# Narrower windows, a longer spread of the first product, and moved work at two seams of a graph network kernel

## The diff under test

- The window of quad q is q + q // 4 + 3 columns instead of q + 10 (3 instead of 10 at quad 0, 41 in both at quad 31), with the same rule in the rows that find the window's base.
- The parts of h are spread over quads 2 to 30 instead of 2 to 28, by new weights.
- The low one-hots of quads 25 and 30 go from ScalarE to VectorE.
- The fourth `attention_columns` goes from behind quad 31 to between the turned blocks 0 and 2; the four fills ahead of block 1 go.
- Block 1 waits for fewer h tiles; ScalarE copies tile 6 between the left casts and tile 7 behind them, and the diffusion step waits for tile 7 only at its last row.
- In the tail ScalarE scales the sums of head 6, which VectorE multiplied; the column statistics come behind head 5's combination; output tile 7 is sent ahead of tile 6.

```diff
--- before.py
+++ after.py
@@ -42,16 +42,16 @@
 NC = GROUP // P
 QC = 4
 NQ = E // (QC * P)
-WIN0 = 10
-KEYS = NT * (NQ - 1 + WIN0)
+WIN0 = 3
+KEYS = NT * (NQ - 1 + (NQ - 1) // 4 + WIN0)
 RING = 5
 LOOK = 3
 H_FROM = 2
-H_TO = 29
+H_TO = 31
 LO_TURN = 16
 WARM = (9, 3, 6, 3)
-FILL_FROM, FILL = 29, (1, 4, 6)
-COLUMNS_AT = {28: (0,), 29: (1,), 30: (2,), 31: (3,)}
+FILL_FROM, FILL = 29, (1, 6)
+COLUMNS_AT = {28: (0,), 29: (1,), 30: (2,)}
 H_BANKS = (2, 3, 4, 5, 2, 3, 4, 5)
 XT_NODES = ((0, P), (P, HALF), (HALF, N))
 ZERO_ACT, ZERO_POOL = 5, 6
@@ -62,7 +62,7 @@
 CT_FIRST = 3
 EVICTED = (1, 2, 0, 3, 4, 5, 6, 7)
 LOW_AFTER = 2
-MORE_ACT = 25
+LO_LATE = (16, 19, 22, 25, 28, 30, 31)
 WINDOW_BANKS = (0, 1, 6, 7)
 
 WSCALE = 64.0
@@ -99,6 +99,7 @@
 W3_BANK = (4, 5, 0, 1, 4, 5, 4, 5)
 UV_BANK = (2, 3, 6, 7, 2, 3, 2, 3)
 NORM_ACT, NORM_DVE = (0, 1, 2, 3, 4, 5, 6), (7,)
+OUT_ORDER = (0, 1, 2, 3, 4, 5, 7, 6)
 DENSE_BANK = (6, 7, 0, 1, 2, 3, 4, 5, 6, 7, 0, 1, 6, 7, 0, 1)
 DENSE_BEFORE = {8: 0, 9: 1, 10: 2, 11: 3, 12: 8, 13: 9, 14: 10, 15: 11}
 EARLY = EARLY_UNITS
@@ -106,7 +107,7 @@
 
 
 def window(q):
-    return q + WIN0
+    return q + q // 4 + WIN0
 
 
 def user_before(banks, t):
@@ -193,7 +194,7 @@
         tmpi = cst[0:NG].rearrange("p a b -> p (a b)").bitcast(I32).rearrange("p (f e) -> p f e", e=GROUP)
         e_dst, e_src, i_hi, i_lo = (tmpi[:, i, :] for i in range(4))
         f_rel, f_off, f_bad, f_lo, f_place, f_key, f_cell, f_far = (tmp[:, i, :] for i in range(4, 12))
-        row_i = sb("row_i", [NG, 2], I32)
+        row_i = sb("row_i", [NG, 3], I32)
         width = sb("width", [NG, 1], F32)
         top = sb("top", [NG, 1], F32)
         base = sb("base", [NG, 1], F32)
@@ -299,14 +300,15 @@
             return chunks(t, q).unsqueeze(1).broadcast_to([P, n, QC])
 
         def lo_by_act(q):
-            return q > 1 and (q % 2 == 0 if q < LO_TURN else q % 3 != 1 or q == MORE_ACT)
+            return q > 1 and (q % 2 == 0 if q < LO_TURN else q not in LO_LATE)
 
         def h_bank(t):
             return H_BANKS[t]
 
         def h_parts(q):
             def upto(i):
-                return NT * KT * sum(37 + j for j in range(H_FROM, i)) // sum(37 + j for j in range(H_FROM, H_TO))
+                return NT * KT * sum(27 + window(j) for j in range(H_FROM, i)) // sum(
+                    27 + window(j) for j in range(H_FROM, H_TO))
 
             return range(upto(q), upto(q + 1)) if H_FROM <= q < H_TO else ()
 
@@ -371,7 +373,7 @@
             sp.wait_ge(S["wx_done"], NT)
             for h in range(2):
                 sp.dma_start(uf[:, h], u_rows[h:h + 1].broadcast_to([P, N])).then_inc(S[f"uf_in{h}"], 16)
-            for t in range(NT):
+            for t in OUT_ORDER:
                 if t in NORM_ACT:
                     sp.wait_ge(S["out_act"], NORM_ACT.index(t) + 1)
                 else:
@@ -383,7 +385,7 @@
         @block.gpsimd
         def _(pool):
             pool.iota(row_i[:, 0:1], [[0, 1]], base=0, channel_multiplier=1).then_inc(S["cols"], 1)
-            pool.iota(first_i[:, 1, :].rearrange("p (q two) -> p q two", two=2), [[-1, NQ], [0, 2]],
+            pool.iota(first_i[:, 1, :].rearrange("p (o q two) -> p o q two", q=4, two=2), [[-5, NQ // 4], [-1, 4], [0, 2]],
                       base=N - WIN0, channel_multiplier=0).then_inc(S["cols"], 1)
             pool.memset(zero[:], 0.0).then_inc(S["cols"], 1)
             pool.memset(first_i[:, 3, 0:LEFT_GROUP], 0).then_inc(S["cols"], 1)
@@ -547,11 +549,11 @@
                 if mine[i - 1] <= FAR_QUAD < q:
                     act.wait_ge(S["tr"], 3)
                     act.activation(far, by_chunk(ps[:, 5, 0:E // P]), ACT.Copy, bias=-1.0).then_inc(S["far_in"], 1)
-                if tiles_up < NT - 1 and h_quad(tiles_up) + 3 <= q:
+                if tiles_up < NT - 2 and h_quad(tiles_up) + 3 <= q:
                     h_upper(tiles_up)
                     tiles_up += 1
 
-            for t in range(tiles_up, NT - 1):
+            for t in range(tiles_up, NT - 2):
                 h_upper(t)
 
             def cast_left(j):
@@ -560,9 +562,10 @@
             act.wait_ge(S["win_free"], LEFT_GROUP)
             cast_left(0)
             cast_left(2)
-            h_upper(NT - 1)
+            h_upper(NT - 2)
             cast_left(4)
             cast_left(6)
+            h_upper(NT - 1)
 
             def evict_turned(t):
                 if t == 0:
@@ -730,6 +733,13 @@
                 act.wait_ge(S["x_added"], LAST - 3)
                 for t in range(NT):
                     scaled_sum(LAST - 2, t)
+                act.wait_ge(S["head_done"], LAST)
+                act.wait_ge(S["x_added"], LAST - 2)
+                for t in range(SPLIT):
+                    scaled_sum(LAST - 1, t)
+                act.wait_ge(S["head_done"], LAST + 1)
+                for t in range(SPLIT, NT):
+                    scaled_sum(LAST - 1, t)
                 act.wait_ge(S["head_done"], LAST + 2)
                 for t in range(*LAST_BANKS[0]):
                     scaled_sum(LAST, t)
@@ -920,17 +930,16 @@
                                        cst[:, j, t * P:(t + 1) * P], id16[:])
                 return ins
 
-            pe.wait_ge(S["cst_left"], 3)
-            fill(FILL[1])
             pe.wait_ge(S["cst_left"], NT // 2)
-            pe.wait_ge(S["acc0"], NT - 1)
-            pe.wait_ge(S["h_lo"], NT - 1)
+            pe.wait_ge(S["acc0"], H_BANKS.index(CT_BANKS[1], 4) + 1)
+            pe.wait_ge(S["h_lo"], H_BANKS.index(CT_BANKS[1], 4) + 1)
             ct_block(1).then_inc(S["ct_done"], 1)
             pe.wait_ge(S["win_free"], NG - 3)
             ct_block(0).then_inc(S["ct_done"], 1)
+            attention_columns(3)
             pe.wait_ge(S["win_free"], NG - 2)
             ct_block(2).then_inc(S["ct_done"], 1)
-            fill(FILL[2])
+            fill(FILL[1])
 
             pe.wait_ge(S["far_in"], 2)
             with pe.If(flag(pe, 0)):
@@ -956,12 +965,14 @@
 
             pe.wait_ge(S["win_free"], NG)
 
-            pe.wait_ge(S["h_hi"], NT)
-            pe.wait_ge(S["acc0"], NT)
+            pe.wait_ge(S["h_hi"], NT - 1)
+            pe.wait_ge(S["acc0"], NT - 1)
+            pe.wait_ge(S["h_lo"], NT - 1)
             pe.wait_ge(S["cts_ready"], 1)
             for j in range(NT):
                 pe.wait_ge(S["adj_ready"], j + 1)
                 if j == NT - 1:
+                    pe.wait_ge(S["acc0"], NT)
                     pe.wait_ge(S["h_lo"], NT)
                 for t in ORDER[0:OUTER]:
                     for v in range(2):
@@ -1284,7 +1295,10 @@
 
             dve.memset(blank, 0.0).then_inc(S["blank_in"], 1)
             dve.wait_ge(S["cols"], 2)
-            link(ts(row_i[:, 1:2], row_i[:, 0:1], 1, None, ALU.arith_shift_right))
+            ts(row_i[:, 1:2], row_i[:, 0:1], 1, None, ALU.arith_shift_right).then_inc(S["wide_in"], 1)
+            ts(row_i[:, 2:3], row_i[:, 0:1], 3, None, ALU.arith_shift_right).then_inc(S["wide_in"], 1)
+            dve.wait_ge(S["wide_in"], 2)
+            link(tt(row_i[:, 1:2], row_i[:, 1:2], row_i[:, 2:3], ALU.add))
             ts(width[:], row_i[:, 1:2], float(WIN0), None, ALU.add).then_inc(S["prep"], 1)
             ts(top[:], row_i[:, 1:2], -1.0, float(N - WIN0), ALU.mult, ALU.add).then_inc(S["prep"], 1)
             ts(low[:], row_i[:, 0:1], float(LEFT_GROUP), float(HALF), ALU.is_ge, ALU.mult).then_inc(S["prep"], 1)
@@ -1380,7 +1394,7 @@
                     key_hots(q + LOOK, 1)
                 if q + LOOK < NQ and not lo_by_act(q + LOOK):
                     lo_hots(q + LOOK)
-                elif tiles_low < NT - 1 and h_quad(tiles_low) + (4 if q < NQ - 2 else 3) <= q:
+                elif tiles_low < NT - 1 and h_quad(tiles_low) + (4 if q < NQ - 2 else 2) <= q:
                     h_lower(tiles_low)
                     tiles_low += 1
                 if q == FAR_QUAD - 3:
@@ -1689,10 +1703,8 @@
                     o = ps[:, 2 + b0:2 + b1, 0:nb * YW].rearrange("p a (b d) -> p a b d", b=nb)
                     c = comb[:, h % 2, t0:t1, :]
                     c4 = c.rearrange("p (a b) d -> p a b d", b=nb)
-                    qh = qc[:, h, t0:t1].rearrange("p (a b) -> p a b", b=nb)
                     dve.wait_ge(S["head_done"], LAST + n)
-                    dve.wait_ge(S["x_added"], LAST - 2)
-                    link(tt(c4, o[:, :, :, 0:DH + 1], qh.unsqueeze(3).broadcast_to([P, b1 - b0, nb, DH + 1]), ALU.mult))
+                    dve.wait_ge(S["scaled"], NT + t1)
                     link(tt(c4, c4, o[:, :, :, DH + 1:YW], ALU.subtract))
                     link(tt(c, c, dense[:, t0:t1, h, :], ALU.add))
                     link(dve.reciprocal(rdf[:, 0, t0:t1], c[:, :, DH]))
@@ -1706,7 +1718,7 @@
                     c = final[:, t0:t1, :]
                     dve.wait_ge(S["head_done"], LAST + 2 + b)
                     if b < 2:
-                        dve.wait_ge(S["scaled"], NT + t1)
+                        dve.wait_ge(S["scaled"], 2 * NT + t1)
```

(4 more changed lines are left out.)

## What the kernel has to compute

```python
# x (1024, 512); 16384 edges, dst sorted, dst = 1024 * uniform ** 2
def _L0_gnn_ref(x, edge_index, W, b, diffusion_weights):
    h = x @ W + b
    adj = zeros(N, N); adj[row, col] = 1; adj[col, row] = 1
    adj = adj + eye(N); adj = adj / maximum(adj.sum(axis=1), 1)
    out = diffusion_weights[0] * h
    cur = h
    for i in range(3):
        cur = adj @ cur
        out = out + diffusion_weights[i + 1] * cur
    return relu(out)

def _L3_gnn_ref(...):          # attention, 8 heads of 64
    for h in range(8):
        Wx = x @ Ws[h] + Wb[h]
        s = leaky_relu(Wx[v_tgt] @ a_w[h, :d] + Wx[v_src] @ a_w[h, d:] + a_b[h], 0.2)
        alpha = segment_softmax(s, v_tgt, n)
        outs.append(segment_sum(alpha[:, None] * Wx[v_src], v_tgt))
    return stack(outs, axis=1).reshape(n, -1)

x = layernorm(x + L0(x)); x = layernorm(x + L1(x)); x = layernorm(x + L2(x)); x = layernorm(x + L3(x))
```

## The kernel as it stood

| what | value |
| --- | --- |
| median of 3 runs | 387.64 us (387.5 to 387.76) |
| the profiled execution | 387.49 us, span 385.6 us |
| granted TensorE clock | 0.991 of full speed |
| PE busy | 370.9 us, 96% |
| DVE busy | 280.7 us, 73% |
| ACT busy | 236.8 us, 61% |
| chain that ended last | PE 86%, DVE 6%, ACT 4% |

### Its profile

The page is one execution under the profiler, slowest core; times in us unless marked ns, Lnnn a source line. Parts: engine busy times, 40 slices in busy tenths (PEclk is TensorE's granted clock), DMA queues, the critical chain, the costliest instruction groups (busy, mean ns, idle before and its releaser), DMA issues.

```text
span 385.6 us, 7754 instructions
## 1 busy us (share of the span) xinstructions
PE 370.9 (96%) x2744; PEld 218.4 (57%) x2744; DVE 280.7 (73%) x606; ACT 236.8 (61%) x404; POOL 99.7 (26%) x91
## 2 busy tenths in 40 slices
PE   8899999999999999999999999999999999999980
PEld 3455585544444444444444444444568889999980
DVE  8999988559985773216755445553995979999994
ACT  8999968587622355212651111468877999999125
POOL 3002000098800468000990000367300000121120
PEclk9999999999999999999999999999999999999996
DMA  5970050033000000000452000134203113110006
GB/s 164 385 231 0 1 197 24 3 111 106 2 0 1 0 2 3 0 2 0 83 97 41 0 0 2 27 70 83 43 1 114 56 54 110 58 57 3 2 3 223
DMA packets 27976, 22.72 MB, mean 59 GB/s; under 512 B 19553, under 2 KB 20769, under 8 KB 27937
## 3 DMA queue, kind: packets, MB, share of 16 engines
q1 hardware_dynamic: 27072, 19.06, 17.0%
q10 hardware_dynamic: 864, 3.15, 2.4%
HBM read 15.87 MB, written 2.13 MB: 47 GB/s over the span
## 4 chain that ended last, share of the span: by engine, by line
PE 86%; DVE 6%; ACT 4%; issue 1%; DMA 1%; SPq 0%; DVEq 0%
PE ps L796 22%; PE ps L1197 9%; PE ps L1138 8%; PE ps L1039 7%; PE ps L1080 7%; PE ps L993 7%; PE ps L1002 7%; PE ps L843 6%; PE ps L968 4%; PE ps L983 4%; PE ps L864 3%; DVE cts L1649 2%; ACT cts L514 2%; PE ps L884 1%; PE ps L919 1%
## 5 line engine op out<-in xcount | busy, mean ns | idle before, releaser
L796 PE MATMUL ps<-big,xTs 128*128 128x512 f16 x384 | 84.3, 379 | 0.0
L796 PEld LDWEIGHTS ps<-big,xTs 128*128 128x128 f16 (+1 forms) x384 | 37.0, 98 | 43.5
L711 ACT ACTIVATE big<-big,uvt 128x1024 bf16<-128x1024 f32 x55 | 58.8, 1151 | 0.0
L612 ACT ACTIVATE big<-xcur,nmr,rstd (+1 forms) x24 | 19.5, 814 | 33.5 <-DVE nmr L1480 33.5
L443 POOL TENSOR_TENSOR big<-xcur,big x16 | 18.5, 1154 | 60.3 <-ACT xcur L613 59.3
L843 PE MATMUL ps<-big,xTs 128*128 128x512 f32 x64 | 32.4, 603 | 0.0
L460 POOL TENSOR_TENSOR xcur<-xcur,c 128x512 f32<-128x512 f32 (+2 forms) x8 | 8.8, 1104 | 88.3 <-DVE c L1683 86.3
L1138 PE MATMUL ps<-big,cst 128*128 128x260 f16 x256 | 29.8, 275 | 0.0
L482 ACT ACTIVATE big<-ps 128x512 f16<-128x512 f32 (+1 forms) x16 | 9.3, 584 | 30.9 <-PE ps L796 30.9
L413 POOL TENSOR_TENSOR big<-xTs,big 128x2048 f16<-128x2048 f32 x4 | 16.2, 4079 | 46.5 <-ACT big L482 46.5
L1039 PE MATMUL ps<-cst,big 128*128 128x512 f16 x128 | 27.8, 379 | 0.3 <-issue 0.3
(11 more groups left out here) (225 smaller groups left out, 706.6 us busy)
## 6 DMA issues: line engine op xcount, KB each, us to landing
big<-u_rows ACTq DMA_DIRECT2D x6, 512.0 KB, 3.8
xcur<-in_x SPq DMA_DIRECT2D x1, 2048.0 KB, 17.3
out<-xcur SPq DMA_DIRECT2D x8, 256.0 KB, 2.6
big<-in_W SPq DMA_DIRECT2D x1, 1024.0 KB, 6.0
xTs<-in_xT SPq DMA_DIRECT2D x1, 1024.0 KB, 10.1
big<-in_W3T SPq DMA_DIRECT2D x1, 1024.0 KB, 13.1
xTs<-in_W1T SPq DMA_DIRECT2D x1, 1024.0 KB, 5.5
xTs<-in_wc SPq DMA_DIRECT2D x1, 1024.0 KB, 8.1
```

Source lines behind the costliest of these rows:

```text
L711: act.activation(above[:, a % AHEAD, :], uf[:, h % 2], ACT.Relu, scale=BIG, bias=vb[:, j, h:h + 1]).then_inc(S["above_in"], 1)
L796: return mm(bank, lhs(k)[a], rhs(k)[b], start=start and k == 0 and n == 0, stop=stop and k == KT - 1 and n == 2)
```

## Forecast, written ahead of the run

TensorE was taken to bound the adjacency counts and VectorE the end. Quads 0.0, seam 0.8, tail 0.6 and output order 0.3 summed to 1.7 us less, 387.64 to 385.9 us, range 385.1 to 386.9.

## Timing with the edit

Run time stayed within half a per cent, down by 0.19%.

The changed kernel takes 386.8 us (median of 22 runs, 386.37 to 387.2), the kernel before 387.56 us (22 runs, 387.06 to 388.19): ratio 0.9981, 95% interval 0.9974 to 0.9987. That is 0.76 us less; 1.7 us were forecast. The profiled execution of the changed kernel took 387.19 us, at the top of its runs, with a span of 385.3 us, so the two spans differ by 0.3 us only.

A forecast was written before the change was run, and what follows sets the result against it.

The forecast's parts named there:

- the quads: Adjacency counts, paced by TensorE: narrower windows and a displaced h part cancel, 0.0 us; the last window ends about where it did.
- the tail: End of kernel, on VectorE: two products (0.56 and 0.29 us) go to idle ScalarE; some 0.6 of the 0.85 us counts.
- the order of the outputs: End of kernel: sending tile 7 ahead of tile 6 takes another 0.3 us, each output issue taking about 0.6 us.
- the seam's term: Behind the quads: columns and fills no longer precede the turned blocks, where VectorE waited 0.86 us; 0.8 us less.
- the two terms: From quad 8 on: spans narrower by 60 columns save 0.8 us, an h part now in the bound stretch costs 0.86 us.
- the displaced part: Before quad 8 four h parts stand instead of five; the fifth, 0.86 us, falls in the stretch TensorE bounds.
- VectorE only gains slack: While adjacency counts are built: VectorE and ScalarE only gain slack, as TensorE sets the pace; no cost priced.
- strongest way to the other side: Left casts end after the quads, turned blocks come 1.5 us later, h part uncovered: 388.3 us; slower overall given 0.03.
- the next limit: Tail: ScalarE's next step waits for the last head's first sums, scaled at 369.81 to 370.54 us, against a 371.16 start before.

## Afterwards

### Why the prediction was only partly right

The forecast was 385.9 us, 1.7 us less than before; measured were 0.76 us less. The direction was right, and the time lies just inside the stated range at its upper end, but the size was less than half; it is just under 0.2% of the time, a size to which the prediction gave a chance of 0.11. Three terms of the sum failed: the quads were to cancel and cost 0.26 to 0.53 us, the tail was to give 0.6 us and gave 0.28, the order of the outputs was to give 0.3 us and gave nothing that the runs show. Together that is 0.9 to 1.15 us of the missing 0.94. All three err the same way, so none hid another; the seam's term held.

**The main cause of what was measured.** Two gains and one loss in the stretch from quad 8 to the first diffusion product, and a little in the tail. The windows alone took 387.49 to 386.8 us and shortened the stretch by 0.68 us. The seam (the fourth group of attention columns and four fills out of the way of the turned blocks) is worth 0.85 us of the stretch: with it put back the kernel took 387.5 us and the gain was gone. Against that stands the new spread of h: with the old spread and all else changed the kernel took 385.72 us, and with only one part of h put back ahead of quad 8 385.82 us, 1.0 to 1.1 us below the changed kernel's 386.8. The new spread takes that part out of TensorE's wait for ScalarE's one-hots ahead of quad 8 (the wait is 0.82 us with the part put back and 1.67 us without it, and quad 8 starts at 18.59 and 18.64 us all the same) and places it where TensorE has no wait to hide it.

**The quads: mechanism right, but the two terms do not cancel.** The prediction said that 60 columns less (0.8 us) and the displaced part (0.86 us) cancel, and that the last window ends where it did. The last window product ended 0.53 us later (0.26 us in the same quads of the kernel with only the order of the outputs undone, counted from quad 8). Three things make it up. The columns gave 0.68 us, not 0.8: the prediction took the slope of 0.013 us per column and quad, which the chain shows between quads 9 and 28, for every column, but with the windows alone the 36 columns of quads 8 to 15 gave 0.33 us (0.009 each) and the other 24 gave 0.35. The part cost its 0.87 us. And a wait, worth 0.26 us between the traces with and without it, was not priced: the prediction said that VectorE only gains slack, but at quad 19 TensorE waited 0.18 us for VectorE, whose one-hots stood in a row behind an instruction stretched from 0.37 to 0.79 us while GpSimd was at work. The four traces with these quads agree on that: in three of them the one-hot took 0.79 or 0.78 us, TensorE waited 0.17 to 0.18 us, and 37.40 to 37.41 us passed from quad 8 to the end of the last window product; in the fourth, with no such wait, 37.14 us. The kernel before has the stretched instruction too (0.79 us at 30.62 us) and no wait behind it.

The prediction's strongest way to the other side, ScalarE's left casts ending after the quads, did not come: they end at 51.00 us, the quads at 56.04, and the turned blocks begin at 55.98.

**The seam: right.** 0.8 us were forecast; VectorE's wait of 0.86 us ahead of its first adjacency row is gone. From the end of the last window product to the first diffusion product it took 3.99 us before and takes 3.14 now, 0.85 us less; with TensorE's old order put back it is 3.99 again.

**VectorE's tail: term mis-sized, 0.28 us instead of 0.6.** Two products (0.56 and 0.29 us) did leave VectorE. The prediction expected the next limit to be the last head's first sums, scaled at 370.54 us. VectorE came later, at 370.88, and that limit was never reached. Two things took the rest. With the column statistics behind head 5's combination, the combination waits 0.24 us for ScalarE's last scaling and the block of head 6 begins 0.35 us later than before. And VectorE's addition of 130 columns took 0.93 us instead of 0.60: it now starts 0.15 us after GpSimd's addition to `xcur` and not 0.48 us after it. In both kernels it ends 0.15 us after GpSimd's, so an earlier start bought nothing there. These two things were not tried apart. In the time itself the tail is hardly seen: with the whole tail put back the kernel took 386.9 us beside 386.8. But counted from the first aggregation product, VectorE's last normalisation starts at 235.45 or 235.46 us in three traces with the old tail and at 235.17 us in five with the new one.

**The order of the outputs: wrong, no gain seen instead of 0.3 us.** The prediction priced the last issue, at 0.6 us each; in the trace of the kernel before the eight issues take 0.33 us in the median and the last 0.76. The last issue does end earlier, at 382.09 instead of 382.75 us, of which 0.27 us are VectorE's. But its data land 3.4 us after its start, where it took 3.2 us before, and the span ends 4.42 to 4.45 us after VectorE's last normalisation in the two kernels and in the one with only the order put back, which took 386.71 us beside 386.8.

The corrected sum, from the changed kernel's own trace: last window product +0.53, seam -0.85, tail -0.28, order 0: -0.60 us, or about -0.87 with the quads 0.27 us shorter, as in the trace without the wait at quad 19. The measured -0.76 lies between.

**Why the two profiled spans show 0.3 us only.** Ahead of the aggregation TensorE's chain has a pause that belongs to no wait in the profile, 0.27 us before and 0.59 us after. In the profiled executions of the six experiments it was 0.57, 0.33, 0.38, 0.55, 0.14 and 0.14 us, and in all eight traces 85.38 us lie between the first diffusion product and the start of the pause. It follows no part of the change, so a difference of 0.3 us is read from the medians and from the stretches on either side of the pause, not from two spans. Here the longer pause takes back the 0.32 us gained ahead of it, and the 0.28 us of the tail are what is left between the spans.

### What to carry to other kernels

Work that fills an engine's gaps is to be placed by where the gaps are: an even spread looks smoother, but the part that leaves a gap in front of a gate is paid in full behind it. Before a rebalancing is credited, find the last gate that another engine sets (here ScalarE's one-hot for quad 8) and count the filler on each side of it. In a tail, shortening one engine's list of work counts only as far as no other engine's operation or transfer pins its end: price the end by the last landing, not by the last issue (here the last issue started 0.2 us sooner, took 0.2 us longer to land, and the end stood).

### What the runs showed of the hardware that was not expected

Where VectorE and GpSimd work at the same time, one of the two takes longer in these traces, and it is not always VectorE. In the changed kernel's timeline, while TensorE is at quads 17 to 19:

```profile
29.95 1.56 POOL L430 TENSOR_SCALAR big<-big,wsum 128x512 f32<-128x512 f32 x1
30.07 0.79 DVE L1347 TENSOR_TENSOR adj<-adj,early 128x416 f16<-128x416 f16 x1
...
32.17 0.35 PE L874 MATMUL ps<-adj,cts 128*128 128x208 f16 x2 [0.18 <-DVE c L1364]
```

and in the kernel with only the order of the outputs undone:

```profile
29.83 2.19 POOL L430 TENSOR_SCALAR big<-big,wsum 128x512 f32<-128x512 f32 x1
29.96 0.37 DVE L1347 TENSOR_TENSOR adj<-adj,early 128x416 f16<-128x416 f16 x1
...
30.85 0.53 DVE L1347 TENSOR_TENSOR adj<-adj,early 128x448 f16<-128x448 f16 x1
```

In the first the key one-hot takes 0.79 us, where its neighbour of the same shape ahead of it takes 0.37 us; in the second GpSimd's takes 0.63 us longer, and the most stretched one-hot takes 0.53 us (at 30.85 us), where its twin takes 0.38. The stretch from quad 8 to the first diffusion product was 40.54 us in the one and 40.29 us (58.82 - 18.53) in the other, with the same instructions in it. That the 0.25 us come from this is a reading of the four traces with these quads and was not isolated. A stretched one-hot does not always cost: with the old spread one took 0.78 us too, and 39.48 us passed all the same, as with one part put back, where the longest took 0.53 us.

The Trainium skill, in "SBUF — State Buffer", section "Who interferes with whom", calls the port pair that the two engines share an exclusive lock, says that a VectorE instruction with two inputs in SBUF contends with a GpSimd instruction that reads SBUF, and that the order of issue decides who blocks. The tail's addition, which ends 0.15 us after GpSimd's in both kernels, agrees. The one-hots do not agree in full: the record of VectorE's instruction in the changed kernel ends at 30.86 us, 0.65 us ahead of the end of GpSimd's, and GpSimd's instruction started first in both traces (29.95 ahead of 30.07 us, 29.83 ahead of 29.96), though VectorE's was stretched in one (0.79 us) and not in the other (0.37 us). GpSimd's spans are rough, and the measurement is left at that.

The pause on TensorE ahead of the aggregation varied between 0.14 and 0.59 us over the eight profiled executions. It stands at the entry of a conditional block. The Trainium skill, in "Runtime: NRT & Kernel Launch", section "Instruction fetch mechanics", says that a taken branch whose target is not in the current window forces a fetch before execution goes on. No run here isolates that, and its cause stays open.
